# Six graph convolutions on one core: the one-hot blocks made once, stored in DRAM and loaded by the later layers

## The chip, the cores and the metric

The kernel runs on one core of one Trainium2 chip. The metric is the device time of one execution in microseconds (us). Everything is float32 unless said otherwise.

## The reference, cut to what matters

The input is a graph of 50000 nodes with 128 features each and 25000 edges, sorted by target. Four blocks follow one another. The first two, three layers each, are the six layers that this change touches:

```python
# block 1, three times (mean over the in-neighbours, then leaky ReLU):
agg = segment_sum(h[src], dst, num_segments=N) * inv_deg
h = leaky_relu(agg @ Wl.T + b + h @ Wr.T, 0.01)
# block 2, three times (normalised adjacency with self loops):
h = relu(segment_sum((h @ W)[src] * norm, dst) + b)     # the first of the three adds x @ Wr + br
# between blocks: x = x + block(h);  h = relu(layernorm(x))
```

The third block is an MLP over nodes and aggregated edge features, the fourth an edge attention. The change leaves both alone.

## The kernel before, in words

Six calls of `conv_layer` run in turn: sage0, sage1, sage2, gcn0, gcn1, gcn2. A layer finds `T_in` (what a neighbour sends) and `S_in` (a node's own part) in DRAM, and must add to each node's own part the sum of what its in-neighbours send.

**Slots.** The 25000 edges lie in 200 chunks of 125 (`EC = 125`). The nodes lie in 98 blocks (`NB`) of 512 (`BLK`), each of 4 tiles of 128. The sorted edges give 592 pairs of one tile and one chunk that overlap, and four pairs make one slot, so a layer has `SLOTS = 148` slots. In one slot:

- GpSimd gathers rows of `T_in` by index, one chunk (125 rows of 512 bytes) for each indirect DMA, into the ring `G` of 16 chunks. The gathers run ahead of the slots, and each waits for the one three before it to land.
- VectorE makes the one-hot block `OH[:, s, :]` (125 x 512): for each edge of the chunk, 1 at the lane of its target. The line is L1410 in stage `onehot`. It is the same block in all six layers, as it comes from the tables `KS` and `lanes` alone.
- TensorE (stage `work`, L1360) multiplies four 125 x 128 pieces of `OH` by the gathered rows, into one of two PSUM buffers `psS`.
- VectorE (stage `add`, L1427, two slots behind) scales the four products and adds them to tiles of the ring `AG`, which holds 56 blocks in SBUF. Each addition waits for the one before it. Where the tiles lie is read from `tabs` into registers first (L1418).

**Blocks.** SyncE's stage `prefill` loads block `it` of `S_in` into `AG` (256 KB, 128 partitions of 2 KB) and the first addition of slot `it` waits for it. From step `OPEN = 52` on, blocks are complete one after another: TensorE transposes block `it - 52`, ScalarE and VectorE apply bias and activation, TensorE multiplies by the next layer's weights, ScalarE (`take`, L1570, L1575, L1582 and L1586) and in some layers VectorE (`take_bias`) copy the result into `To` and `So`, rings of two, and SyncE stores both (`store_next`, L1116). Layers sage2 and gcn2 also load and store the residual `X` and normalise; sage2 stores and gcn0 loads a further block.

**Order.** `sweep` writes out, for each engine, step after step; in a step each live stage runs once, in the order of the list `stages`. All plain DMAs of a layer are issued by SyncE, in that order, so a wait in one stage holds what stands behind it. A layer has thus three stretches: a *ramp* of about 54 steps (slots and prefill only), a *middle* of about 44 (slots, prefill, results), and a *rest* of 50 (slots and results, no prefill). A few steps without slots end it.

**Another transfer of 125 rows.** Ahead of the layers, L922 stores `pre_rows`, 125 partitions with four rows of 2 KB each, 1000 KB for each DMA, also from SyncE.

Of the kernel before, what the change touches and what calls it, by code (L numbers as in the profile page):

```python
# [15 lines left out]
P = 128  # L16
# [1202 lines left out]

def conv_layer(nc, k, name, by_dst, kind, T_in, S_in, WS, bias=None, w_next=None, two=False, row_bias=None,  # L1220
               T_out=None, S_out=None, w_res=None, res_bias=None, gT_in=None, gT_out=None, x_in=None, x_out=None,
               x_real=False, h_out=None):


    sage, ends, proj, nxt = kind == "sage", x_in is not None, w_res is not None, w_next is not None
# [2 lines left out]
    with Phase(nc, name) as ph:  # L1228
        AG = ph.sb("AG", [P, RB * BLK])
        G = ph.sb("G", [EC, RG * D])  # L1230
        OH = ph.sb("OH", [EC, 2, BLK])
        psS = [ph.ps(f"psS{u}", [P, BLK]) for u in range(2)]
        pre, gat = ([ph.sem(f"{x}{u}") for u in range(4)] for x in ("pre", "gat"))
        hot, arrived, done, added, passed = (ph.sem(x) for x in ("hot", "arrived", "done", "added", "passed"))
        turned, evac, lrelud, mult, out, outS, resid = (
            ph.sem(x) for x in ("turned", "evac", "lrelud", "mult", "out", "outS", "resid"))
# [30 lines left out]
        with nc.Block() as block:  # L1267
# [19 lines left out]

            @block.sync
            def _(sp):
                def prefill(it):  # L1290
                    it.wait(sp, freed, 1, 1 - RB)
                    sp.sem_inc(passed, 1)
                    it.wait(sp, added, SUB, -3 * SUB)
                    load_rows(sp, ring(it).rearrange("p (k d) -> p k d", k=SUB), S_in, it, pre[it.mod(4)])

                def load_x(it):
                    it.wait_ring(sp, sx, RX)
                    sp.sem_inc(passed, 1)
                    it.wait(sp, normed, 1, 1 - RX)
                    load_rows(sp, X[:, it.mod(RX), :, :], x_in, it, lx[it.mod(RX)], real=x_real)  # L1300

                def load_g(it):
                    it.wait(sp, lrelud, 1, -3)
                    sp.dma_start(gT[:, it.mod(4), :], feature_rows(gT_in, it)).then_inc(lg[it.mod(4)], 16)

                def store_x(it):
                    it.wait(sp, joined, 1, 1)
                    store_rows(sp, x_out, X[:, it.mod(RX), :, :], it, sx[it.mod(RX)])

                def store_h(it):  # L1310
                    it.wait(sp, normed, 1, 1)
                    store_rows(sp, h_out, Hn[:, it.mod(2), :, :], it, sh[it.mod(2)])

                def store_g(it):
                    it.wait(sp, evac, 1, 1)
                    sp.dma_start(feature_rows(gT_out, it), hT[:, it.mod(2), :]).then_inc(sg[it.mod(2)], 16)

                def store_next(it):
                    it.wait(sp, out, 1, 1)
                    store_rows(sp, T_out, To[:, it.mod(2), :, :], it, st[it.mod(2)])  # L1320
                    it.wait(sp, outS, 1, 1)
                    store_rows(sp, S_out, So[:, it.mod(2), :, :], it, ss[it.mod(2)])

                stages = [(0, NB, prefill)]
                if proj:
                    stages += [(OPEN, NB, load_g)]
                if ends:
                    stages += [(OPEN, NB, load_x), (OPEN + 6, NB, store_x)]
                if h_out is not None:
                    stages += [(OPEN + 8, NB, store_h)]  # L1330
                if gT_out is not None:
                    stages += [(OPEN + 8, NB, store_g)]
                if nxt:
                    stages += [(OPEN + (10 if ends else 7), NB, store_next)]
                sweep(sp, stages, cuts=[RB, OPEN + NB - 1], unroll=8 if ends else 4)
                for u in range(8):
                    if ends:
                        sp.wait_ge(sx[u], 16 * len(range(u, NB, 8)))
                for u in range(2):
                    if h_out is not None:  # L1340
                        sp.wait_ge(sh[u], 16 * (NB // 2))
                    if gT_out is not None:
                        sp.wait_ge(sg[u], 16 * (NB // 2))
                    if nxt:
                        sp.wait_ge(st[u], 16 * (NB // 2))
                        sp.wait_ge(ss[u], 16 * (NB // 2))

            @block.tensor
            def _(pe):
                def work(it):  # L1350
                    s = it.mod(2)
                    _, at = nc.values_load_multi_w_load_instructions(
                        tabs[32:33, bass.ds(it.lin(SUB), SUB)], engines=(mybir.EngineType.PE,), min_val=0,
                        max_val=(RG - 1) * D, skip_runtime_bounds_check_because="a ring's places, masked")
                    need = pe.value_load(tabs[64:65, bass.ds(it.lin(), 1)], min_val=1, max_val=NC)
                    it.wait(pe, hot, 1, 1)
                    pe.wait_ge(arrived, need)
                    it.wait(pe, added, SUB, -SUB)
                    for m in range(SUB):
                        last = nc.tensor.matmul(psS[s][:, m * P:(m + 1) * P], OH[:, s, m * P:(m + 1) * P],  # L1360
                                                G[:, bass.ds(at[m], D)], start=True, stop=True)
                    last.then_inc(done, 1)

                def turn(it):
                    s = it.mod(2)
                    if ends:
                        it.wait(pe, normed, 1, 1)
                    else:
                        it.wait(pe, added, SUB, SUB * (OPEN - 1))
                    it.wait(pe, evac, 1, -1)  # L1370
                    for m in range(SUB):
                        src = Hn[:, s, m, :] if ends else ring_tile(it, m)
                        last = nc.tensor.transpose(psT[s][:, m * P:(m + 1) * P], src, k["ident"][:, :])
                    last.then_inc(turned, 1)

                def project(it):
                    s = it.mod(2)
                    it.wait_ring(pe, lg)
                    it.wait(pe, lrelud, 1, -1)
                    nc.tensor.matmul(psR[s][:, :], w_res, gT[:, it.mod(4), :], start=True, stop=True)\  # L1380
                      .then_inc(resid, 1)

                def multiply(it):
                    s = it.mod(2)
                    it.wait(pe, lrelud if inner or proj else evac, 1, 1)
                    it.wait(pe, out, 1, -1)
                    it.wait(pe, outS, 1, -1)
                    if two:
                        last = multiply_block(nc, psO, hT, it, w_next)
                    else:  # L1390
                        for m in range(SUB):
                            last = nc.tensor.matmul(psO[s][:, m * P:(m + 1) * P], hT[:, s, m * P:(m + 1) * P],
                                                    w_next, start=True, stop=True)
                    last.then_inc(mult, 1)

                stages = [(0, SLOTS, work)]
                if nxt:
                    lag = OPEN + 4 if ends else OPEN
                    stages += [(lag, NB, turn)]
                    if proj:  # L1400
                        stages += [(lag, NB, project)]
                    stages += [(lag + (2 if inner or proj else 1), NB, multiply)]
                sweep(pe, stages, loop=False)

            @block.vector
            def _(dve):
                def onehot(it):
                    s = it.mod(2)
                    it.wait(dve, done, 1, -1)
                    nc.vector.tensor_tensor(  # L1410
                        OH[:, s, :].rearrange("e (k n) -> e k n", k=SUB),
                        k["lanes"][0:EC, :].unsqueeze(1).broadcast_to([EC, SUB, P]),
                        k["KS"][:, bass.ds(it.lin(SUB), SUB)].unsqueeze(2).broadcast_to([EC, SUB, P]),
                        ALU.is_equal).then_inc(hot, 1)
# [83 lines left out]
                                                                  row_bias[:, :], ALU.mult, ALU.add)  # L1498
                    last.then_inc(outS, 1)

                stages = [(2, SLOTS, add), (0, SLOTS, onehot)]
                if inner:
                    stages += [(OPEN + 2, NB, leak)]
                if proj:
# [573 lines left out]
def gnn_kernel(nc, a, out):  # L2078
    with ExitStack() as ctx:
# [3 lines left out]
        def dram(name, shape, dt=F32):  # L2083
            return nc.dram_tensor(name, shape, dt, kind="Internal").ap()
# [13 lines left out]
            "f_w1": sb("f_w1", [P, DFF]), "f_w2": sb("f_w2", [P, FG, D]), "f_b1": sb("f_b1", [P, FG]),  # L2098
            "f_b2c": sb("f_b2c", [P, 1]), "g1c": sb("g1c", [P, 1]), "b1c": sb("b1c", [P, 1]),
            "g2": sb("g2", [P, D]), "b2": sb("b2", [P, D]),  # L2100
            "AGG": dram("AGG", (NPAD, D)), "PRE": dram("PRE", (E + P, HID)),
            "QT": dram("QT", (NPAD, D)), "KV": dram("KV", (NPAD, 2 * D)),
        }
        HA, HB = dram("HA", (NPAD, D)), dram("HB", (NPAD, D))
# [16 lines left out]
        with ExitStack() as early:  # L2121
            for name in ("count", "one", "start", "first"):
# [18 lines left out]
        first_layer(nc, k, a["x"], s_w(0), T[0], S[0])  # L2141
        inv, dinv = k["WS_inv"], k["WS_dinv"]
        conv_layer(nc, k, "sage0", by_dst, "sage", T[0], S[0], inv, bias=k["s_b"][:, 0:1], w_next=s_w(1), two=True,
                   T_out=T[1], S_out=S[1])
        conv_layer(nc, k, "sage1", by_dst, "sage", T[1], S[1], inv, bias=k["s_b"][:, 1:2], w_next=s_w(2), two=True,
                   row_bias=k["s_row"], T_out=T[0], S_out=S[0])
        conv_layer(nc, k, "sage2", by_dst, "sage", T[0], S[0], inv, w_next=g_w(0), T_out=T[1], S_out=S[1],
# [51 lines left out]
```

## Time and profile before

| what | value |
|---|---|
| median of 3 runs | 8705.39 us (8698.05 to 8711.38) |
| the profiled execution's own time | 8715.25 us |
| span in its trace | 8713.5 us, granted clock 0.808 |
| the six layers | about 2004 to 5608 us of the span |
| DMA traffic | 1357.32 MB, mean 156 GB/s |

Spans and windows are in us from the first instruction. "PEclk" is the granted clock of TensorE as a share of its full speed; 0.50 stands for its lower level. "DMA share" is the mean busy share of the core's 16 DMA engines. A letter q behind an engine's name means its sequencer.

### The profile page before, as it was taken

The numbers are of one execution on the slowest core, as the hardware profiler recorded it, in microseconds if no ns is written. First come the engines' busy times: TensorE is split into PE (matmuls) and PEld (weight loads), VectorE is DVE, ScalarE is ACT, GpSimd is POOL, SyncE is SP. The second block draws the span as 40 slices with busy tenths as digits, with TensorE's granted clock in tenths as the row PEclk, the third lists the DMA queues.
The fourth block names the chain that finished last, engine by engine and source line by source line (L and its number), as shares of the span: only waits on it lengthen the run. The fifth ranks groups of instructions, "written<-read, shape, count | busy, mean of one in ns | idle before, by whom it ended". The sixth has DMA issues, their size and how long they took to land. (4 is left out here: it accounts for less than half of the span.)

```text
span 8713.5 us, 152518 instructions
## 1 busy us (share of the span) xinstructions
PE 6139.7 (70%) x30044; PEld 4434.3 (51%) x30044; DVE 5703.8 (65%) x18839; ACT 3110.7 (36%) x8019; POOL 4326.3 (50%) x3897
## 2 busy tenths in 40 slices
PE   5759966497979865667776743499998932222998
PEld 1324412176877655556556643388887621111554
DVE  6967769587778776656567777544444334444898
ACT  0422204262523236634614324422222410000887
POOL 0754407646554432234354443255553047777899
PEclk9989959797979865558969855599999965555999
DMA  4023310086756466647655565556665952222554
GB/s 192 2 99 120 120 79 1 4 288 189 228 159 214 157 201 226 204 158 227 195 155 191 163 185 179 170 181 191 192 190 176 347 178 50 50 50 54 162 167 137
DMA packets 854320, 1357.32 MB, mean 156 GB/s; under 512 B 209272, under 2 KB 324070, under 8 KB 852958
## 3 DMA queue, kind: packets, MB, share of 16 engines
q1 hardware_dynamic: 487116, 929.10, 32.1%
q0 software_dynamic: 213888, 244.08, 11.6%
q10 hardware_dynamic: 152978, 180.04, 5.7%
q8 instruction: 163, 2.67, 0.1%
q14 instruction: 175, 1.43, 0.1%
HBM read 697.22 MB, written 655.64 MB: 155 GB/s over the span
## 5 line engine op out<-in xcount | busy, mean ns | idle before, releaser
L1279 POOL DMA_INDIRECT gcn_G<-T,by_dstother x600 | 761.0, 1268 | 1079.5 <-PE gcn_psS L1360 676.6
L1279 POOL DMA_INDIRECT sage_G<-T,by_dstother x600 | 754.6, 1258 | 941.3 <-PE sage_psS L1360 675.7
L1360 PE MATMUL gcn_psS<-gcn_G,gcn_OH 125*128 x3552 | 730.3, 370 | 557.4 <-DVE gcn_OH L1410 407.4
L1360 PEld LDWEIGHTS gcn_psS<-gcn_G,gcn_OH 125*128 125x128 f32 x3552 | 627.0, 266 | 657.9 <-issue 657.4
L1427 DVE SCALAR_TENSOR_TENSOR sage_AG<-sage_psS,WS_inv,sage_AG 128x128 f32 x1776 | 622.0, 350 | 387.1 <-DVE sage_AG L1427 170.0
L1427 DVE SCALAR_TENSOR_TENSOR gcn_AG<-gcn_psS,WS_dinv,gcn_AG 128x128 f32 x1776 | 622.6, 351 | 338.8 <-DVE gcn_AG L1427 170.5
L1360 PE MATMUL sage_psS<-sage_G,sage_OH 125*128 x3552 | 669.3, 348 | 154.7 <-DVE sage_OH L1410 108.9
L1360 PEld LDWEIGHTS sage_psS<-sage_G,sage_OH 125*128 125x128 f32 x3552 | 602.1, 253 | 236.1 <-issue 230.8
L876 PE MATMUL e_psS<-e_msg,e_same 125*125 125x136 f32 x400 | 158.6, 499 | 740.1 <-issue 552.0
L1714 ACT ACTIVATE mlp_HT<-mlp_psH,m_b 128x512 f32<-128x512 f32 x392 | 269.6, 688 | 772.6 <-PE mlp_psH L1663 772.6
L1638 POOL DMA_INDIRECT mlp_R<-PRE,ridx x392 | 422.2, 1077 | 193.3 <-issue 109.6
L1663 PEld LDWEIGHTS mlp_psH<-ident,mlp_R 128*128 128x128 f32 x3136 | 412.8, 192 | 188.4 <-issue 188.4
L876 PEld LDWEIGHTS e_psS<-e_msg,e_same 125*125 125x125 f32 x400 | 98.9, 309 | 800.5 <-issue 800.5
L1696 DVE TENSOR_TENSOR mlp_X<-mlp_psO,mlp_X 128x512 f32<-128x512 f32 x98 | 67.8, 692 | 602.6 <-PE mlp_psO L1674 602.6
L773 POOL DMA_INDIRECT e_G<-KV,by_dstother x200 | 247.4, 1237 | 412.9 <-SPq L764 352.2
L1663 PE MATMUL mlp_psH<-ident,mlp_R 128*128 128x128 f32 x3136 | 414.1, 275 | 0.0
L1660 PE MATMUL mlp_psH<-mlp_hT,m_w 128*128 128x512 f32 x784 | 403.1, 596 | 4.6 <-DMA mlp_R<-PRE,ridx 4.6
L1210 PE MATMUL sage_psO<-s_w,sage_hT 128*128 128x256 f32 x1568 | 378.5, 385 | 32.5 <-DVE sage_So L1489 20.8
L913 POOL DMA_INDIRECT pre_G<-in_edge_attr_dram,by_srcother x200 | 249.1, 1245 | 272.6 <-PE pre_psT L973 221.7
L1674 PE MATMUL mlp_psO<-m_w,mlp_HT 128*128 128x128 f32 x3136 | 366.0, 275 | 0.0
L855 ACT ACTIVATE e_msg<-e_sc 125x8 f32<-125x8 f32 x200 | 41.7, 209 | 898.1 <-DVE e_sc L820 898.1
L1674 PEld LDWEIGHTS mlp_psO<-m_w,mlp_HT 128*128 128x128 f32 x3136 | 358.0, 192 | 0.0
(360 smaller groups left out, 16257.8 us busy)
## 6 DMA issues: line engine op xcount, KB each, us to landing
sage_AG<-S SPq DMA_DIRECT2D x294, 256.0 KB
T<-sage_To SPq DMA_DIRECT2D x294, 256.0 KB
S<-sage_So SPq DMA_DIRECT2D x294, 256.0 KB
gcn_AG<-S SPq DMA_DIRECT2D x294, 256.0 KB
T<-gcn_To SPq DMA_DIRECT2D x196, 256.0 KB
S<-gcn_So SPq DMA_DIRECT2D x196, 256.0 KB
KV<-qkv_out ACTq DMA_DIRECT2D x98, 512.0 KB, 4.5
PRE<-pre_rows SPq DMA_DIRECT2D x50, 1000.0 KB
```

Of the source, the lines that this page charges most:

```text
L773: pool.indirect_dma_start(out=G[c % RE][:, :], out_offset=None, in_=table, in_offset=bass.IndirectOffsetOnAxis(ap=t["other"][:, c:c + 1], ...
L876: ins = nc.tensor.matmul(psS[s][0:EC, 0:W], same[:, s, :], values, start=True, stop=first)
L913: pool.indirect_dma_start(out=G[g % 2][:, m, :], out_offset=None, in_=table, in_offset=bass.IndirectOffsetOnAxis(ap=t["other"][:, c:c + 1] ...
L1210: last = nc.tensor.matmul(psO[2 * s + m // 2][:, m % 2 * 2 * D:(m % 2 + 1) * 2 * D], hT[:, s, m * P:(m + 1) * P], w, start=True, stop=True)
L1279: pool.indirect_dma_start(out=G[:, c % RG * D:(c % RG + 1) * D], out_offset=None, in_=T_in[:, :], in_offset=bass.IndirectOffsetOnAxis(ap=b ...
L1360: last = nc.tensor.matmul(psS[s][:, m * P:(m + 1) * P], OH[:, s, m * P:(m + 1) * P], G[:, bass.ds(at[m], D)], start=True, stop=True)
L1427: nc.vector.scalar_tensor_tensor(here, psS[s][:, m * P:(m + 1) * P], WS[:, bass.ds(it.lin(SUB, m), 1)], here, ALU.mult, ALU.add)\
L1638: pool.indirect_dma_start(out=R[:, s % RL, m, :], out_offset=None, in_=pre, in_offset=bass.IndirectOffsetOnAxis(ap=k["ridx"][:, c:c + 1], ...
L1660: nc.tensor.matmul(psH[g][:, :], k["m_w1"][:, 0, g * P:(g + 1) * P], hT[:, u % 2, :], start=True, stop=True)
L1663: last = nc.tensor.matmul(psH[g][:, m * P:(m + 1) * P], R[:, u % RL, m, g * P:(g + 1) * P], k["ident"][:, :], start=False, stop=True, skip ...
L1674: last = nc.tensor.matmul(psO[s][:, m * P:(m + 1) * P], HT[:, s, g, m * P:(m + 1) * P], k["m_w2"][:, g, :], start=g == 0, stop=g == HG - 1)
L1714: nc.scalar.activation(HT[:, u % 2, g, :], psH[g][:, :], ACT.Relu, bias=k["m_b1"][:, g:g + 1]).then_inc(relud1, 1)
```

## The change

The ring `OH` grows from two to four blocks. Layer sage0 (`makes=True`) still makes each one-hot block on VectorE, and SyncE now also stores it to a new DRAM tensor `OH` of 148 x 125 rows of 2 KB. The other five layers make none: SyncE loads block `it` (125 partitions of 2 KB, 250 KB) as the first thing in step `it`, once slot `it - 4` has been multiplied, and TensorE waits for that load in place of VectorE.

```diff
-        OH = ph.sb("OH", [EC, 2, BLK])
+        OH = ph.sb("OH", [EC, 4, BLK])
-        pre, gat = ([ph.sem(f"{x}{u}") for u in range(4)] for x in ("pre", "gat"))
+        pre, gat, oh = ([ph.sem(f"{x}{u}") for u in range(4)] for x in ("pre", "gat", "oh"))
...
+                def hot_rows(it):
+                    return k["OH"][bass.ds(it.lin(EC), EC), :]
+
+                def store_hot(it):
+                    it.wait(sp, hot, 1, 1)
+                    sp.dma_start(hot_rows(it), OH[:, it.mod(4), :]).then_inc(oh[it.mod(4)], 16)
+
+                def load_hot(it):
+                    it.wait(sp, done, 1, -3)
+                    sp.dma_start(OH[:, it.mod(4), :], hot_rows(it)).then_inc(oh[it.mod(4)], 16)
...
-                stages = [(0, NB, prefill)]
+                stages = [(2, SLOTS, store_hot)] if makes else [(0, SLOTS, load_hot)]
+                stages += [(0, NB, prefill)]
...
+                for u in range(4):
+                    sp.wait_ge(oh[u], 16 * (SLOTS // 4))
...
-                    it.wait(pe, hot, 1, 1)
+                    if makes:
+                        it.wait(pe, hot, 1, 1)
+                    else:
+                        it.wait_ring(pe, oh)
...
-                        last = nc.tensor.matmul(psS[s][:, m * P:(m + 1) * P], OH[:, s, m * P:(m + 1) * P],
+                        last = nc.tensor.matmul(psS[s][:, m * P:(m + 1) * P], OH[:, it.mod(4), m * P:(m + 1) * P],
...
                 def onehot(it):
-                    s = it.mod(2)
-                    it.wait(dve, done, 1, -1)
+                    it.wait(dve, done, 1, -3)
+                    it.wait_ring(dve, oh, 4)
                     nc.vector.tensor_tensor(
-                        OH[:, s, :].rearrange("e (k n) -> e k n", k=SUB),
+                        OH[:, it.mod(4), :].rearrange("e (k n) -> e k n", k=SUB),
...
-                stages = [(2, SLOTS, add), (0, SLOTS, onehot)]
+                stages = [(2, SLOTS, add)]
+                if makes:
+                    stages += [(0, SLOTS, onehot)]
...
-            "AGG": dram("AGG", (NPAD, D)), "PRE": dram("PRE", (E + P, HID)),
+            "AGG": dram("AGG", (NPAD, D)), "PRE": dram("PRE", (E + P, HID)), "OH": dram("OH", (SLOTS * EC, BLK)),
```

## Rows read from the trace of the kernel before

**Rows 1.** The page's head and part 5: one-hot blocks, three layers in each group.

```profile
span 8713.5 us, 152518 instructions
...
L1410 DVE TENSOR_TENSOR sage_OH<-lanes,KS 125x512 f32<-125x512 f32 x444 | 302.5, 682 | 21.8 <-PEq L125 21.7 <-issue 0.2
```

**Rows 2.** Windows, L1410 alone: window, length, busy (count), PEclk, DMA share, GB/s.

```profile
2020.00:2120.00 100.00, 27.03 (x40) 0.67 0.52 145
2160.00:2300.00 140.00, 26.57 (x39) 1.00 0.79 249
2300.00:2440.00 140.00, 31.40 (x46) 1.00 0.60 201
2620.00:2760.00 140.00, 25.91 (x39) 1.00 0.76 238
2760.00:2940.00 180.00, 33.80 (x50) 1.00 0.49 169
3160.00:3300.00 140.00, 12.95 (x19) 0.71 0.70 235
3480.00:3700.00 220.00, 21.96 (x33) 0.58 0.61 205
3980.00:4160.00 180.00, 25.94 (x38) 0.94 0.77 239
4180.00:4360.00 180.00, 26.69 (x40) 0.98 0.62 193
4580.00:4740.00 160.00, 23.92 (x35) 0.90 0.61 196
4780.00:4900.00 120.00, 23.25 (x34) 1.00 0.53 173
5100.00:5300.00 200.00, 23.85 (x35) 0.50 0.62 198
5380.00:5560.00 180.00, 23.22 (x34) 0.50 0.52 163
```

**Rows 3.** Timeline of VectorE, ramp of sage0: start, us, instruction, idle before.

```profile
2050.45 0.68 DVE L1410 TENSOR_TENSOR sage_OH<-lanes,KS 125x512 f32<-125x512 f32 x1
2051.09 0.35 DVE L1427 SCALAR_TENSOR_TENSOR sage_AG<-sage_psS,WS_inv,sage_AG 128x128 f32 x1
...
2052.88 0.68 DVE L1410 TENSOR_TENSOR sage_OH<-lanes,KS 125x512 f32<-125x512 f32 x1
```

**Rows 4.** Line L1418, same stretch: min/median/max ns, first and last start.

```profile
L1418 DVEq TENSOR_LOAD <-tabs x8: 340/344/418, 2050.4 to 2068.4; - x8
```

**Rows 5.** Waits, middle of sage0 (2170:2290): us in total, times, longest.

```profile
ACT sage_To L1570 <- DMA S<-sage_So: 60.9, 34, 3.2
```

**Rows 6.** Waits, middle of gcn2 (5100:5300), columns as before.

```profile
PE gcn_psS L1360 <- DVE gcn_OH L1410: 124.6, 34, 4.9
```

**Rows 7.** DMA view, 1122:1131.5: one 125-row store of L922, alone.

```profile
DMA packets 505, 1.02 MB, mean 108 GB/s; under 512 B 5, under 2 KB 5, under 8 KB 505
```

**Rows 8.** Windows: L922's store; first four prefills of sage0; loads of 100 partitions (L425).

```profile
1115.00:1120.00 5.00, 1.00 0.33 127
2006.50:2007.50 1.00, 0.50 1.01 387
524.50:525.00 0.50, 0.50 0.69 236
```

**Rows 9.** DMA queues, middle of sage0 (2170:2290): packets, MB, share of 16 engines.

```profile
q1 hardware_dynamic: 14460, 26.33, 66.5%
q0 software_dynamic: 3577, 2.91, 11.4%
```

**Rows 10.** DMA queues, ramp of sage0 (2010:2130), the same columns.

```profile
q1 hardware_dynamic: 6487, 11.81, 34.5%
q0 software_dynamic: 5811, 4.73, 16.0%
```

More of the change, by code:

```diff
@@ L1221, in conv_layer @@
                T_out=None, S_out=None, w_res=None, res_bias=None, gT_in=None, gT_out=None, x_in=None, x_out=None,
-               x_real=False, h_out=None):
+               x_real=False, h_out=None, makes=False):
     sage, ends, proj, nxt = kind == "sage", x_in is not None, w_res is not None, w_next is not None
@@ L2143, in gnn_kernel @@
         conv_layer(nc, k, "sage0", by_dst, "sage", T[0], S[0], inv, bias=k["s_b"][:, 0:1], w_next=s_w(1), two=True,
-                   T_out=T[1], S_out=S[1])
+                   T_out=T[1], S_out=S[1], makes=True)
         conv_layer(nc, k, "sage1", by_dst, "sage", T[1], S[1], inv, bias=k["s_b"][:, 1:2], w_next=s_w(2), two=True,
```

## The prediction, on record before the changed kernel ran

> **What bounds the kernel now.** I read the groups of instructions first, for what the change takes away. VectorE makes 444 one-hot blocks in three layers at 682 ns, so 888 in all, of which 740 would go: 505 us of VectorE's time [rows 1]. Whether that is worth anything has to be read stretch by stretch. So I laid windows over the steady part of each and counted the one-hot blocks, one for each slot; length over count is the time of a slot [rows 2]:
>
> | stretch (slots) | sage0 | sage1 | sage2 | gcn0 | gcn1 | gcn2 |
> |---|---|---|---|---|---|---|
> | ramp (54) | 2.50 | as sage0 | as sage0 | as sage0 | as sage0 | as sage0 |
> | middle (44) | 3.59 | 3.59 | 7.37 | 4.74 | 4.57 | 5.71 |
> | rest (50) | 3.04 | 3.60 | 6.67 | 4.50 | 3.53 | 5.29 |
>
> In the ramp VectorE goes round without waiting for another engine: a slot is four additions and a one-hot block, 2.43 us from one block to the next [rows 3]. In the middle of sage0 the wait that ends last is ScalarE's for the store of `So` two blocks back, 34 times, 60.9 us of 120 [rows 5]: two buffers and the time that a store takes to land set the pace, while the engines show a share of 0.79. In gcn2 TensorE waits for the one-hot block 124.6 us of 200 [rows 6]; VectorE is the bound there. The other stretches I take by their slot times alone.
>
> **What the change removes.** In gcn2 the block stands in the middle of VectorE's chain and its removal is worth at most 0.66 us a slot, the step from its start to the next instruction in the ramp (2050.45 to 2051.09 is 0.64) [rows 3]. In the ramp it is worth much less. The registers for the next additions are read by VectorE's sequencer while the block is being made: the read starts at 2050.4 and takes 344 ns [rows 4], its waits follow, and the next addition starts at 2051.09 [rows 3]. Without the block nearly the same time passes. I take 0.13 us a slot as saved; the bounds are nothing and 0.47 (the 2.50 less four additions 0.51 apart, the 2.43 less 0.64 over 3.5). The removed waits of TensorE on `hot` go to the load.
>
> **What it adds.** Sage0 stores 148 blocks of 256,000 bytes, the five others load 148 each: 888 transfers, 227 MB. What does one cost? Bytes alone say 0.66 us (0.256 MB at the 387 GB/s that the first four prefills reach at a share of 1.01) [rows 8]. But the block has 125 partitions, and the trace has one other plain DMA of 125 partitions. L922's store, alone on the engines for 5 us, keeps a share of 0.33 and moves 127 GB/s [rows 8]. That is five engines of sixteen (0.31) at full pace. Its packets say the same: 505, of which 500 are the rows and 5 are small ones that close an engine's part [rows 7]; a load of 100 partitions, which ten engines could share evenly, shows 0.69 [rows 8]. So I take it that the one-hot transfers run on five engines, 25 rows on each: 0.256 MB at 127 GB/s is 2.02 us of these five, three times what the bytes say. The five are the same each time or not; if they changed from transfer to transfer, the mean share would count, and that is the first rival's sum.
>
> The Trainium skill ("DMA: Bandwidth & Descriptors", section on why a DMA increments its semaphore by 16) states the rule behind this: a DMA from SyncE is split over the largest number of engines up to 16 that divides the slowest dimension of both sides, and they are the lowest-numbered ones. By that rule 125 rows take 5 engines, always the same, and the sum is the one below; if all 16 took part it would be the first rival's. The trace agrees with 5 of 16 in Rows 7 and 8; no row shows which five.
>
> **The sum: five engines per slot.** Each of the five must do in a slot its sixteenth of the other transfers as well. Prices of one 128-partition transfer (0.262 MB): 0.68 us at 387 GB/s [rows 8], 0.79 in sage0's middle (0.665 x 120 us / 26.33 MB = 3.03 us per MB) [rows 9], 0.92 in the ramp, by the same working [rows 10]. Gathers: 200 for 148 slots, 0.0865 MB a slot, at 4.06 to 4.70 us per MB 0.35 to 0.41 us [rows 9, 10]. The one-hot transfer: 2.02 alone, in traffic more by the ratio of the prices above, 2.35 (x 0.79/0.68) and in the ramp up to 2.7. I take 0.74, 0.38 and 2.20, about the middle between the lone and the crowded row, since both will queue. A slot then needs 2.58 us plus 0.74 for each other transfer. Others: ramp 1; middle 3, 3, 6, 4, 3, 4 from sage0 to gcn2; rest one less each. A stretch takes the larger of this and what it took:
>
> - ramp: 3.32 against 2.50, +0.82 x 54 x 6 = +266. VectorE's 0.13 is lost below it.
> - sage0 and sage1, middle: 4.80 against 3.59, +1.21 x 88 = +106.
> - sage0, rest: 4.06 against 3.04, +51. sage1, rest: against 3.60, +23.
> - sage2: 7.02 and 6.28 stay below 7.37 and 6.67, 0. VectorE's saving is none there, as I let it stand at its slot time.
> - gcn0: 5.54 against 4.74, +35; 4.80 against 4.50, +15.
> - gcn1: 4.80 against 4.57, +10; 4.06 against 3.53, +27.
> - gcn2: 5.54 against 5.71, -7; 4.80 against 5.29, -25. Here VectorE's relief shows, cut short by the engines.
>
> Together +501 us on the profiled 8715, whose span is 8713.5 and which stands 10 above the median of the runs. On the median that is 9206; a little is lost in each change of stretch, and I say **9230 us**.
>
> The wait of four blocks is not the price. `load_hot` is issued when slot `it - 4` is multiplied and has three slots, 7.5 us in the ramp, to land; 2.0 to 2.7 us of transfer fit in, so the loads are late only because the five engines fall behind. Queued behind SyncE's new wait are prefill and stores; it is on a multiplication that comes earlier than the addition prefill waits for, so it costs nothing. In sage0 `store_hot` waits for a block made 0.7 us after those additions, and pushes prefill and the stores back by that: inside the three slots of slack for prefill, up to 0.35 a slot (half, with two buffers) for the stores if the engines do not bind, up to 0.35 x 94 = 33 us. TensorE waits more everywhere, and its clock may sink (below).
>
> **Ends.** With all prices low (0.68, 0.36, 2.02) the same working gives ramp 3.06 (+181), middles of sage +73, rests of sage +42, gcn0 +16, gcn1 +10, gcn2 5.10 and 4.63 (its floor of 0.66 less) -60: +262, 8967. With all high (ramp 0.92 + 0.38 + 2.67 = 3.97; elsewhere 0.79, 0.41, 2.35): ramp +476, sage middles +136, rests +102, sage2 +6, gcn0 +84, gcn1 +65, gcn2 +1: +870, about 9575.
>
> **Rivals.**
> - *All sixteen engines, or five that change.* Then a block costs like another 256 KB transfer. By the rows that is 0.55 us where stores bind (3.59 against 3.04 with and without prefill) and 0.24 in gcn0 (4.74 against 4.50) [rows 2]. Sage0 +28 and, with 0.4 for a fourth transfer, +18 each for the two sage middles, sage2 +38, gcn0 +23, gcn1 +14, gcn2 -39 (0.66 less 0.24, x 94), ramps -35: +65, 8770. For it: the store of L922 has another layout on the DRAM side. Against it: share and packets.
> - *Faster: the transfers stay hidden.* Shares of 0.49 to 0.53 in the ramp and in some rests [rows 2] look like room. Then VectorE's relief counts: ramps 0.13 x 270 = -35, sage1's rest down to sage0's 3.04 -28, gcn1's rest -33, gcn2 -62: about 8547. It decides if a block costs less than about 1.4 us of its engines in the ramp (2.50 less 0.74 less 0.38); the lone store says 2.02.
> - *The clock falls too.* TensorE has 1.00 in sage0's rest and 0.50 in gcn2, where it waits most [rows 2]. The 3.04 us slot, full at 1.00, would be 6.08 at the lower level (1.2 GHz). If the sage middles and rests spend a third of their slots there, they average about 5.1 in place of 4.4, +0.7 x 188 = +130 above the forecast, and with crowded prices 9700.
>
> **How the numbers follow.** Five engines, without the clock: 0.74, own range 8940 to 9600. With the clock: 0.12. Sixteen: 0.08. Faster 0.05, no change by offsetting 0.01. Leaving out the cases at 8770 and 8550, and the far end of the clock's, the range is **8940 to 9650**. Change of over 0.2% (17 us) is about what a measurement of this kernel can tell: faster 0.06, same 0.02, slower 0.92.
>
> **What would show it.** Ramp slots of 3.1 to 3.9 us in all six layers, sage0's too, in which only a store is added. TensorE's L1360 waiting for the DMA of `OH` in the ramps, VectorE waiting for TensorE. Packets of a one-hot transfer on the plain queue 130, not 141. DMA share in the ramp well below 1 (about 0.6) while it is the bound. Gcn2 the only layer that gets shorter, sage2 about as before. I am wrong if the ramp stays near 2.5, if share goes above 0.8 there, or if loads are late while the engines are idle, which would be latency.

## The result, and the profile after

The changed kernel takes 9340.17 us in the median of 4 runs (9337.34 to 9352.80), beside 8708.38 us (8698.05 to 8715.70) for the kernel before. The ratio is 1.073 with a 95% interval of 1.0715 to 1.0747: 632 us slower, inside the predicted range and 110 us above the predicted 9230. The span is 9335.6 us.

The page's row of the plain DMA queue, first after and then before (packets, MB, share of 16 engines):

```profile
q1 hardware_dynamic: 602556, 1156.45, 37.6%
```

```profile
q1 hardware_dynamic: 487116, 929.10, 32.1%
```

The difference is 227 MB and 115440 packets for 888 transfers, 130.0 each: the 125 rows and 5 more, as in the lone store of [rows 7]. The page's packets under 512 B rise from 209272 to 213712, by 4440, and that is 5 a block. All the time is lost in the six layers. The one-hot blocks are no longer made in five of them, so slots are counted by the additions, four for each: length x 4 / count answers to [rows 2]. Windows of the kernel after, L1445 alone (window, length, busy and count, PEclk, DMA share, GB/s), three for each layer in order:

```profile
2040.00:2200.00 160.00, 60.60 (x174) 0.50 0.55 167
2240.00:2460.00 220.00, 56.44 (x161) 0.92 0.66 202
2460.00:2680.00 220.00, 63.82 (x182) 0.92 0.58 177
2740.00:2900.00 160.00, 65.05 (x186) 0.50 0.61 179
2920.00:3080.00 160.00, 50.61 (x145) 0.97 0.77 255
3120.00:3260.00 140.00, 52.62 (x152) 1.00 0.66 233
3360.00:3480.00 120.00, 50.98 (x146) 0.50 0.63 190
3540.00:3800.00 260.00, 49.63 (x142) 0.58 0.78 258
3880.00:4120.00 240.00, 49.13 (x140) 0.59 0.73 240
4240.00:4380.00 140.00, 56.85 (x162) 0.50 0.61 180
4420.00:4600.00 180.00, 46.63 (x133) 0.91 0.79 258
4640.00:4840.00 200.00, 57.87 (x165) 0.97 0.72 232
4940.00:5080.00 140.00, 56.13 (x160) 0.50 0.59 177
5120.00:5280.00 160.00, 43.84 (x125) 0.80 0.69 222
5320.00:5500.00 180.00, 57.23 (x164) 0.81 0.58 195
5620.00:5720.00 100.00, 42.10 (x120) 0.50 0.61 183
5780.00:5940.00 160.00, 41.30 (x118) 0.50 0.81 259
5980.00:6200.00 220.00, 63.13 (x180) 0.50 0.72 233
```

Slot times in us, each as before / forecast / after:

| | sage0 | sage1 | sage2 | gcn0 | gcn1 | gcn2 |
|---|---|---|---|---|---|---|
| ramp | 2.50 / 3.32 / 3.68 | 2.50 / 3.32 / 3.44 | 2.50 / 3.32 / 3.29 | 2.50 / 3.32 / 3.46 | 2.50 / 3.32 / 3.50 | 2.50 / 3.32 / 3.33 |
| middle | 3.59 / 4.80 / 5.47 | 3.59 / 4.80 / 4.41 | 7.37 / 7.37 / 7.32 | 4.74 / 5.54 / 5.41 | 4.57 / 4.80 / 5.12 | 5.71 / 5.54 / 5.42 |
| rest | 3.04 / 4.06 / 4.84 | 3.60 / 4.06 / 3.68 | 6.67 / 6.67 / 6.86 | 4.50 / 4.80 / 4.85 | 3.53 / 4.06 / 4.39 | 5.29 / 4.80 / 4.89 |

Times the slots of each stretch (54, 44, 50) the differences from before add up to 308 + 158 + 144 = 610 us; the spans differ by 622. Half of the loss is in the ramps. The ramp of 2.50 before is measured in sage0 alone and was taken over for the others; windows of additions there give 2.52 to 2.58 us, so the loss of the ramps is some 14 us smaller than the table says. The column to look at in the windows is the DMA share: 0.55 to 0.63 in the ramps, which looks like idle engines. In the ramp of sage1 TensorE waits for the load (waits, 2740:2900: us in total, times, longest):

```profile
DVE sage_AG L1445 <- PE sage_psS L1378: 71.6, 46, 2.4
PE sage_psS L1378 <- DMA sage_OH<-OH: 48.4, 36, 2.2
```

The loads are late by up to 2.2 us on 36 of about 46 slots, and VectorE, which went round without a wait in [rows 3], waits for TensorE 1.6 us a slot. The timeline of TensorE there (start, us, instruction, idle before) shows the 8 matmul instructions of a slot, 2.07 us together at the lower level of the clock, with the wait for the load in front of each slot:

```profile
2801.84 2.07 PE L1378 MATMUL sage_psS<-sage_G,sage_OH 125*128 x8 [1.91 <-DMA sage_OH<-OH]
2805.30 2.07 PE L1378 MATMUL sage_psS<-sage_G,sage_OH 125*128 x8 [1.39 <-DMA sage_OH<-OH]
```

### The profile page after: what moved, and what is told of

The parts are those of the page before. It is cut to its first block and busy times, and to the rows that moved or that the text cites. A ratio compares the mean times of both kernels' runs of the same rounds, so it can differ in the third digit from the quotient of the medians.

```text
span 9335.6 us, 154343 instructions
## 1 busy us (share of the span) xinstructions
PE 6323.9 (68%) x30044; PEld 4561.9 (49%) x30044; DVE 5303.0 (57%) x18099; ACT 3088.0 (33%) x8019; POOL 4270.0 (46%) x3897
## 2 busy tenths in 40 slices
DMA packets 969757, 1584.64 MB, mean 170 GB/s; under 512 B 213712, under 2 KB 328510, under 8 KB 968398
## 5 line engine op out<-in xcount | busy, mean ns | idle before, releaser
L1280 POOL DMA_INDIRECT sage_G<-T,by_dstother x600 | 735.1, 1225 | 1344.1 <-PE sage_psS L1378 958.0
L1280 POOL DMA_INDIRECT gcn_G<-T,by_dstother x600 | 724.7, 1208 | 1362.6 <-PE gcn_psS L1378 891.7
L1378 PE MATMUL gcn_psS<-gcn_G,gcn_OH 125*128 x3552 | 780.6, 389 | 645.5 <-DVE gcn_AG L1445 375.7
L1445 DVE SCALAR_TENSOR_TENSOR sage_AG<-sage_psS,WS_inv,sage_AG 128x128 f32 x1776 | 622.5, 351 | 749.5 <-PE sage_psS L1378 408.5
L1378 PEld LDWEIGHTS gcn_psS<-gcn_G,gcn_OH 125*128 125x128 f32 x3552 | 672.0, 283 | 750.9 <-issue 750.3
L1445 DVE SCALAR_TENSOR_TENSOR gcn_AG<-gcn_psS,WS_dinv,gcn_AG 128x128 f32 x1776 | 623.0, 351 | 662.9 <-PE gcn_psS L1378 384.8
L1378 PE MATMUL sage_psS<-sage_G,sage_OH 125*128 x3552 | 720.3, 367 | 364.6 <-DVE sage_AG L1445 160.9
L1378 PEld LDWEIGHTS sage_psS<-sage_G,sage_OH 125*128 125x128 f32 x3552 | 635.5, 267 | 477.9 <-issue 475.1
L1210 PE MATMUL sage_psO<-s_w,sage_hT 128*128 128x256 f32 x1568 | 408.6, 407 | 93.7 <-ACT sage_So L1602 48.7
L1595 ACT ACTIVATE gcn_To<-gcn_psO,dinv 128x128 f32<-128x128 f32 x784 | 224.2, 372 | 495.4 <-DMA T<-gcn_To 198.5
L1210 PEld LDWEIGHTS sage_psO<-s_w,sage_hT 128*128 128x128 f32 x1568 | 300.9, 202 | 158.4 <-issue 73.3
```

Source lines behind the costliest of these rows:

```text
L1210: last = nc.tensor.matmul(psO[2 * s + m // 2][:, m % 2 * 2 * D:(m % 2 + 1) * 2 * D], hT[:, s, m * P:(m + 1) * P], w, start=True, stop=True)
L1280: pool.indirect_dma_start(out=G[:, c % RG * D:(c % RG + 1) * D], out_offset=None, in_=T_in[:, :], in_offset=bass.IndirectOffsetOnAxis(ap=b ...
L1445: nc.vector.scalar_tensor_tensor(here, psS[s][:, m * P:(m + 1) * P], WS[:, bass.ds(it.lin(SUB, m), 1)], here, ALU.mult, ALU.add)\
```

## The experiments

The theory: a block of 125 rows runs on five of the sixteen engines, and these five set the pace of a slot. The rivals: its bytes, the wait for a load of any shape, what a store or a load holds up in SyncE's order. Each run was compared with the kernel before on the same chip (medians 8699 to 8706 us there), so a difference between two runs can be off by those 7 us. The diffs are cut to the lines that matter.

### 128 rows in place of 125

```diff
-        OH = ph.sb("OH", [EC, 4, BLK])
+        OH = ph.sb("OH", [P, 4, BLK])
-                    return k["OH"][bass.ds(it.lin(EC), EC), :]
+                    return k["OH"][bass.ds(it.lin(P), P), :]
```

> The changed kernel with one-hot blocks of 128 partitions in DRAM and SBUF in place of 125 (three rows of zeros, never read), so 2.4% more bytes in each transfer. Theory, five engines: 128 rows spread over all sixteen, the block costs like any other 256 KB transfer, and the time is that of the first rival, 8770 us (8720 to 8840), packets of a block 144 in place of 130, ramp slots back to 2.4 to 2.6 us. Rival, bytes or the wait for a load of any shape: the time stays above 9200 us.

Measured: 8689.16 us, ratio 0.998 (0.9971 to 0.9990), 651 us less than the changed kernel with 5 MB more to move, and 31 us below the range given. So the whole loss goes with the number of rows and not with the bytes, which by themselves cost a little less than VectorE's relief brings. The plain queue of this kernel, and of the two that follow in the next section (126 and 124 rows):

```profile
q1 hardware_dynamic: 614988, 1161.94, 40.9%
```

```profile
q1 hardware_dynamic: 611436, 1158.30, 42.3%
```

```profile
q1 hardware_dynamic: 600780, 1154.62, 36.2%
```

Less the 487116 of before and over 888, these are 144.0, 140.0 and 128.0 packets a block: 128 + 16, 126 + 14, 124 + 4. The ramp of sage1 in the kernel with 128 rows (windows, additions alone) is 2.44 us a slot at a share of 0.90, so now the engines are nearly full and still in time:

```profile
2540.00:2640.00 100.00, 57.41 (x164) 0.69 0.90 257
```

### 124 and 126 rows

```diff
-                    return k["OH"][bass.ds(it.lin(EC), EC), :]
+                    return k["OH"][bass.ds(it.lin(P), 124), :]
...
-                    sp.dma_start(OH[:, it.mod(4), :], hot_rows(it)).then_inc(oh[it.mod(4)], 16)
+                    sp.dma_start(OH[0:124, it.mod(4), :], hot_rows(it)).then_inc(oh[it.mod(4)], 16)
...
```

> The changed kernel with 124 rows of each block stored and loaded, so 0.8% fewer bytes; the last edge of each chunk is left out of five layers. Theory, the number of engines follows the number of rows: 124 is divided by 4 but not by 5 to 16, so four engines carry 31 rows each where five carried 25. A block's price rises from 2.20 to 2.73 us, in 794 slots outside sage2: +420 on 9340, 9760 us (9600 to 9950), and 128 packets a block. Rival, bytes or row count as such: 9300 to 9350 us.

The load is cut to 124 rows in the same way as the store. In the second kernel of this section 124 is 126. Measured: 9610.57 us, ratio 1.105 (1.1035 to 1.1072). With 124, one row less makes the kernel 270 us slower; no account by bytes does that. The size was over-forecast by 150 us, but lies in the range given. The ramp of sage1 takes 3.88 us a slot in place of 3.44, with a share of 0.52:

```profile
2770.00:2930.00 160.00, 57.81 (x165) 0.50 0.52 160
```

> The same with 126 rows (two more than in the run before, one of them zeros that are never read). Theory: 126 is divided by 14, so fourteen engines carry 9 rows each, and the time is near that of 128 rows: 8690 us (8670 to 8760), 140 packets a block. Rival, only multiples of 16 or 8 rows spread well: above 8900 us.

Measured: 8783.91 us, ratio 1.0097 (1.0081 to 1.0114). Between 124 and 126 rows lie 827 us. It is 24 us above the range given and 95 us slower than 128 rows, with less to move; in its ramp of sage1 the share reads 1.00 at 231 GB/s, where 128 rows had 0.90 at 257:

```profile
2550.00:2650.00 100.00, 52.29 (x149) 0.55 1.00 231
```

Fourteen engines with 9 rows each would be 0.09 us a slot dearer than sixteen with 8 (0.74/8); that is an estimate of up to 80 us over 888 slots, if the engines bind in all of them. Why the share is so high is open.

### The removal alone

```diff
-                stages = [(2, SLOTS, store_hot)] if makes else [(0, SLOTS, load_hot)]
+                stages = []
...
-                        it.wait_ring(pe, oh)
+                        pe.wait_ge(hot, 1)
...
+                if not makes:
+                    nc.vector.memset(OH[:, :, :], 0.0).then_inc(hot, 1)
```

> The removal alone: sage0 makes its blocks and stores nothing; the other five layers neither make nor load one, they multiply by blocks that are zero throughout (so their sums over edges are left out). Theory, the sequencer hides the block in the ramp: 8550 us (8500 to 8600), ramp slots of sage1 to gcn2 at 2.35 to 2.45 us, gcn2's slots 0.6 us shorter. Rival, the block's 682 ns are all on VectorE's path wherever it is busy: ramp slots 2.03 us and 8400 us or less.

Measured: 8565.89 us, ratio 0.984 (0.9823 to 0.9856): 140 us less, where 505 us of instructions are gone from VectorE. The timeline of VectorE in the ramp of sage1 answers to [rows 3]:

```profile
2553.06 0.35 DVE L1444 SCALAR_TENSOR_TENSOR sage_AG<-sage_psS,WS_inv,sage_AG 128x128 f32 x1 [0.16 <-DVE sage_AG L1444]
2553.84 0.35 DVE L1444 SCALAR_TENSOR_TENSOR sage_AG<-sage_psS,WS_inv,sage_AG 128x128 f32 x1 [0.43 <-DVE sage_AG L1444]
...
2556.16 0.35 DVE L1444 SCALAR_TENSOR_TENSOR sage_AG<-sage_psS,WS_inv,sage_AG 128x128 f32 x1 [0.43 <-DVE sage_AG L1444]
```

From the first addition of a slot to that of the next are 2.32 us, against 2.43: a gain of 0.11 for a block of 0.68. Where the block stood, VectorE is now idle 0.43 us: its sequencer starts to read the registers at 2553.18, beside the last addition, takes 343 ns for it, and the next slot's first addition follows at 2553.84.

### Making the block as well as loading it

```diff
-                stages = [(2, SLOTS, add)]
-                if makes:
-                    stages += [(0, SLOTS, onehot)]
+                stages = [(2, SLOTS, add)] + ([(0, SLOTS, onehot if makes else spare)] if makes or spares else [])
```

`spare` is `onehot` into another tile, in sage1 and the three gcn layers.

> The changed kernel (125 rows loaded), and sage1, gcn0, gcn1 and gcn2 make each block on VectorE as well, into a spare tile that nobody reads. It asks what not making a block is worth while the five engines bind. Theory, the engines set the pace and VectorE's work lies under it: nothing in ramps and middles, something in gcn2's rest and at most 60 us in all, 9340 to 9400 us. Rival, the relief is worth the same with and without the transfers (140 us in the run of the removal alone): 9460 us or more.

Measured: 9343.01 us, ratio 1.0737 (1.0720 to 1.0753), the same as the changed kernel. The relief is worth 140 us by itself, about 20 of them in sage2, which is left out here; once five engines set the pace, it is worth nothing that can be measured in the whole time. The trace hints at it in gcn2: 5.57 and 5.33 us a slot in middle and rest with the block made (windows below) against 5.42 and 4.89 without. The profiled execution was the slowest of the five, though, 9383 us:

```profile
5820.00:5980.00 160.00, 39.82 (x115) 0.50 0.79 250
6020.00:6200.00 180.00, 47.10 (x135) 0.50 0.65 211
```

### Stores in all six layers, first and last in a step

All layers get `makes=True`. In the second kernel the store also moves behind the others:

```diff
-                stages = [(2, SLOTS, store_hot)] if makes else [(0, SLOTS, load_hot)]
-                stages += [(0, NB, prefill)]
+                stages = [(0, NB, prefill)]
...
+                stages += [(2, SLOTS, store_hot)]
                 sweep(sp, stages, cuts=[RB, OPEN + NB - 1], unroll=8 if ends else 4)
```

> All six layers make their blocks on VectorE and store them in 125 rows; none is loaded. Theory, the price is the five engines' time, whichever way the block goes: as sage0 (3.6 us ramp slots, 5.4 in the middle), so each layer slows by at least what it did in the changed kernel, gcn2 too as it has no relief: 9400 to 9700 us. Rival, the price is TensorE's wait for a load that comes late: without loads only what sage0 pays, some 35 to 200 us a layer less, under 9200 us.

Measured: 9871.65 us, ratio 1.1345 (1.1316 to 1.1374). The rival falls, as no layer loads anything and the time is far above its 9200. The theory's range ended 172 us too low as well.

> All six layers make and store 125-row blocks, as in the run with 9872 us, but SyncE issues the block's store as the last thing of a step and not the first. Theory A, the store costs more than the load because SyncE's wait for the block holds prefill and results behind it: 400 us or more less, 9300 to 9500 us. Theory B, a store of 125 rows costs more than a load because of what its five engines do with it: within 100 us of 9872.

Measured: 9667.66 us, ratio 1.1103 (1.1083 to 1.1124): 204 us less, between the two. The place in SyncE's order is worth 204 us over six layers, but with it out of the way this kernel (9668) is still 325 us slower than the one of the section before (9343), which moves the same bytes: it loads in five layers, and stores in sage0 alone.

The two kernels take the same in the ramps and part behind them. Ramp and rest of sage1 with stores are 3.51 and 4.97 us a slot (windows, additions alone):

```profile
2750.00:2900.00 150.00, 60.00 (x171) 0.50 0.57 177
3180.00:3380.00 200.00, 56.18 (x161) 0.97 0.56 171
```

With loads they are 3.47 and 3.68:

```profile
2750.00:2900.00 150.00, 60.64 (x173) 0.50 0.61 180
3160.00:3300.00 140.00, 53.00 (x152) 1.00 0.64 226
```

So beside prefill alone, a store issued last costs what a load costs; the 325 us arise in middles and rests, where results are stored as well. The third kernel takes five engines out of it:

> All six layers make and store blocks, of 128 partitions, issued first in a step. If five engines are the price of the stores too: sage0 pays about 50 us for it in the run with 128 rows, so six layers pay 150 to 300 us, 8860 to 9000 us. If SyncE's wait for the block is a good part of it, that part is here as well: 9100 us or more.

Measured: 8897.54 us, ratio 1.0229 (1.0212 to 1.0246), 974 us less than with 125 rows. Six layers of stores pay 974 us for the five engines, where one layer of stores and five of loads paid 651.

The traces differ in two more things. One is SyncE. Line L1116, the stores of results, `T` alone, as min/median/max ns of one issue: in sage0 of the changed kernel (2300:2400), where blocks are stored, in sage1 of it (2940:3060), where they are loaded, and in sage1 of the kernel with six layers of stores (3000:3200):

```profile
L1116 SPq DMA_DIRECT2D T<-sage_To x20: 332/834/2538, 2299.4 to 2399.6; - x20
```

```profile
L1116 SPq DMA_DIRECT2D T<-sage_To x27: 338/350/355, 2941.8 to 3056.6; - x27
```

```profile
L1116 SPq DMA_DIRECT2D T<-sage_To x35: 333/1270/2769, 3001.1 to 3194.8; - x35
```

With the blocks stored, SyncE is held in the issue of a DMA, and what stands behind goes out late. But the loss does not go with it. In the gcn layers of the kernel with six layers of stores the median is 333 ns (first line below), as in the kernel before (second line), and they lose as much: from its first addition to the next layer's, gcn1 takes 777 us where the changed kernel takes 649, and sage1 724 where that takes 593. And single issues of over 2 us occur in the kernel before too (third line):

```profile
L1116 SPq DMA_DIRECT2D T<-gcn_To x196: 332/333/2167, 4618.7 to 5913.7; - x196
```

```profile
L1116 SPq DMA_DIRECT2D T<-sage_To x294: 332/333/1247, 2156.8 to 3813.5; - x147
L1116 SPq DMA_DIRECT2D S<-gcn_So x196: 332/378/2667, 3972.4 to 4933.9; - x196
```

The other is who waits. Where blocks are stored, TensorE waits for VectorE's block, and by the code VectorE may make a block only when the store of four slots back has landed; where they are loaded, VectorE waits for no block. In gcn2 of the kernel with the store last (waits, 6200:6500) TensorE waits so for 204 us of 300, at most 12.3 us at a time; in [rows 6] it was 125 of 200, at most 4.9:

```profile
PE gcn_psS L1380 <- DVE gcn_OH L1430: 203.7, 47, 12.3
```

Which of these is the cause of the 325 us, or whether something else is behind both, was not tried.

### Versions that gain

Layer by layer the run with 128 rows gains in gcn2 to speak of (587 us from its first addition to its last, 646 before), and pays in sage0 (517 us to the first addition of sage1, 464 before). Sage2, at about 7 us a slot, has room for the store. So here blocks have 128 rows, sage2 stores them, gcn2 loads them, and all other layers make theirs as before:

```diff
-                   gT_out=GT, x_in=a["x"], x_out=X1, x_real=True)
+                   gT_out=GT, x_in=a["x"], x_out=X1, x_real=True, mode="store")
-        conv_layer(nc, k, "gcn2", by_dst, "gcn", T[1], S[1], dinv, x_in=X1, x_out=X2, h_out=HA)
+        conv_layer(nc, k, "gcn2", by_dst, "gcn", T[1], S[1], dinv, x_in=X1, x_out=X2, h_out=HA, mode="load")
```

> Blocks of 128 partitions; all layers but gcn2 make theirs on VectorE, sage2 also stores them, gcn2 alone loads them. Theory: sage2's slots of 7 us have room for a transfer on sixteen engines (0 to +20 us), gcn2 gains 0.66 us a slot less 0.24 for the transfer (-40 us, up to -62): 8640 to 8700 us. Rival, gcn2's pace is not VectorE's: no gain, 8700 to 8750 us.

Measured: 8661.70 us, ratio 0.9955 (0.9938 to 0.9972), 44 us less than the kernel before. Middle and rest of gcn2 (windows, additions alone) are 5.00 and 4.83 us a slot, against 5.71 and 5.29:

```profile
5100.00:5260.00 160.00, 44.91 (x128) 0.50 0.88 282
5320.00:5500.00 180.00, 52.16 (x149) 0.50 0.75 234
```

The last version adds loads to gcn0 and gcn1 where only prefill runs beside them:

```diff
+    loads = {"load": SLOTS, "ramp": OPEN}.get(mode, 0)
...
-                stages = [(2, SLOTS, store_hot)] if makes else [(0, SLOTS, load_hot)]
+                stages = [(2, SLOTS, store_hot)] if stores else [(0, loads, load_hot)] if loads else []
...
-                    stages += [(0, SLOTS, onehot)]
+                    stages += [(loads, SLOTS - loads, onehot)]
```

> The version that stores 128-row blocks in sage2 and loads them in gcn2 (8662 us), and gcn0 and gcn1 load the blocks of their first 52 slots and make the other 96. Theory: with 128 rows a ramp slot is shorter by 0.1 to 0.15 us where the block is loaded, and middle and rest stay as in the kernel before: 12 to 16 us less, about 8648 us. Rival, the gathers of the ramp come late behind the loads: 8662 us or more.

Measured: 8640.23 us, ratio 0.9934 (0.9921 to 0.9948), 59 us less than the kernel before. Against the version above it is about 20 us less, a little more than the 12 to 16 expected. The ramp of gcn0 takes 2.42 us a slot (first window) where the version above took 2.58 (second):

```profile
3840.00:3940.00 100.00, 57.57 (x165) 0.68 0.90 258
```

```profile
3840.00:3940.00 100.00, 54.08 (x155) 0.52 0.51 139
```

## Why the prediction was right, and where it was not

- **Five engines.** Right, and shown three ways: 130.0 packets a block, 651 us back with 128 rows, 270 us more with 124. That they are the same five each time, the trace doesn't show by name; the slots of 3.3 to 3.7 us in the ramps at a share of about 0.6 say it, as five that changed would by the first rival's sum have cost what sixteen do, and sixteen gave 2.44 us. Rows 7 and 8, one lone store elsewhere in the program, were enough to tell it. The rule of the Trainium skill ("DMA: Bandwidth & Descriptors", section on why a DMA increments its semaphore by 16) gives 4, 5, 14 and 16 engines for 124, 125, 126 and 128 rows, and the traces agree in all four (4, 5, 14 and 16 small packets a block).
- **The slot as a sum over five engines.** Forecast 3.32 in the ramps, measured 3.29 to 3.68; for the five loading layers the 15 stretches are off by 0.17 us in the mean of their sizes; misses of both signs cancel in middles and rests (together -2 us), and the ramps add 23 us. The term that was mis-sized is sage0: a store was priced like a load. It came to 3.68, 5.47 and 4.84 where 3.32, 4.80 and 4.06 were forecast, 19 + 30 + 39 = 88 us of the 109 that the stretches miss. The text had seen that the store stands ahead of prefill and results and put up to 33 us on it. That is not where sage0's excess comes from. With the store last in a step its middle and rest still take 5.71 and 5.00 us a slot (windows 2240:2440 with 140 additions, 2460:2680 with 176), and from its first addition to the next layer's it takes 708 us, against 702 in the changed kernel; the 204 us of the place came mostly from gcn1 and gcn2. What is left is what storing costs beyond loading where results are stored too, and its cause is open.
- **Sage1 and gcn1.** Sage1's middle and rest were forecast too long (4.80 and 4.06 against 4.41 and 3.68), gcn1's too short (4.80 and 4.06 against 5.12 and 4.39). In gcn1 `PEclk` fell from 0.90 and 1.00 to 0.80 and 0.81, the side effect that the third rival described; in middle and rest of sage1 and sage0 it stayed at 0.92 and above, and the rival's +130 us did not come. In the ramps it stood between 0.56 and 0.67 before and at 0.50 after, but there TensorE had time left and waited for the load. No run separates the clock from the rest of gcn1's excess.
- **VectorE's relief.** 0.13 us a slot in the ramp was forecast, 0.11 measured; the removal alone gave 8566 us against 8550. That gcn2 would keep some of it beside five engines is borne out by its slots (0.15 and 0.44 us a slot in middle and rest), and in the whole time it is below what can be measured. The bound of at most 0.66 us a slot was too low: gcn2's middle fell by 0.79, from 5.71 to 4.92 us, with the removal alone (window 5020:5180, 130 additions).
- **The first rival's price.** 8770 us for sixteen engines was too high by 81 us. The price of a fourth transfer, 0.4 us a slot from windows before and after prefill ends, also holds what else changes there. Gcn2's gain was priced at 39 us, and came to 54 where it loads alone: 0.71 us on 44 slots of its middle and 0.46 on 50 of its rest.
- **Which layers get shorter.** Gcn2 was named as the only one, and sage2 as about unchanged. The forecast's own terms say otherwise: with the ramp, gcn2 is +44 - 7 - 25 = +12 us and sage2 +44. By the slot times gcn2 came to +45 - 13 - 20 = +12, and sage2 to +50, nearly all of it in the ramp. No layer got shorter.
- **The wait for the ring of four.** Loads were late by up to 2.2 us with five engines, and with sixteen they are not the bound (ramp slots 2.44), as forecast: not latency, but the pace of the engines.

## What to carry to other kernels

Before a transfer is added, look at how many rows it has, and at its small packets in the trace: a mean share of about 0.6 was here five engines at their limit beside eleven with time to spare. Pad the rows so that all sixteen engines share them: here 2.4% more bytes in each block (128 rows for 125) were worth 651 us. And ask what an engine's removed work covered: 505 us of VectorE's instructions were worth 140 alone, and nothing where another resource set the pace.

## What was not expected of the hardware

- 126 rows on fourteen engines are 95 us slower than 128 on sixteen, at a share of 1.00 and 231 GB/s in the ramp against 0.90 and 257.
- The issue of a plain DMA takes SyncE about 0.35 us. Where 125-row blocks are stored, in sage0 and sage1, its median is 0.8 to 1.3 us; where they are loaded in sage1 it stays at 0.35. The gcn layers of the kernel with six layers of stores show no such rise, and lose as much.
- With equal bytes and the store last in a step, making and storing 125-row blocks in all six layers costs 325 us more than loading them in five. In the ramps the two cost the same. The cause is open.
